# Two gathered tiles of x[src] fetched by SyncE, a row at a time by a number in a register

## The diff under test

`BY_ROWS = {23: 0, 47: 24}`: in groups 23 and 47 the last of the four `x[src]` tiles is no longer gathered by GpSimd. SyncE fetches it into a buffer of its own, `x_rows`: for each of the 128 rows it loads the row's number from `src_tab` into a register and starts one DMA of 512 bytes from `x` at that address. It does six rows (`PER_STEP`) at the head of each step of its list, for group 23 in steps 0 to 21 and for group 47 in steps 24 to 45. Step s is the one in which it stores group s - 4. TensorE waits for the rows as well before it turns these two groups. Some increments of semaphores that nobody waited for are dropped, which frees a semaphore for the rows.

```diff
+    BY_ROWS = {23: 0, 47: 24}
+    PER_STEP = 6
...
+        x_rows = early(D)
...
+        rows_in = sem("rows_in")
...
+        def by_rows(g, t):
+            return g in BY_ROWS and t == G - 1
...
+            def fetch_row(g, p):
+                i = g * G + G - 1
+                row = sp.value_load(src_tab[p:p + 1, i:i + 1], min_val=0, max_val=N - 1)
+                sp.dma_start(x_rows[p:p + 1, :], x[bass.ds(row, 1), :]).then_inc(rows_in, 16)
+
             load_attributes(0)
             for s in range(FIRST, GROUPS + 4):
+                for n, (g, begin) in enumerate(BY_ROWS.items()):
+                    if s == begin and n == 0:
+                        sp.wait_ge(lists_in, 96)
+                    if s == begin and n > 0:
+                        sp.wait_ge(xs_T, list(BY_ROWS)[n - 1] + 1)
+                    if begin <= s < begin + -(-P // PER_STEP):
+                        for p in range((s - begin) * PER_STEP, min(P, (s - begin + 1) * PER_STEP)):
+                            fetch_row(g, p)
...
                 for t, idx in enumerate(columns(src_tab, g)):
-                    gather(tile(xs[:, g % XS, :], t), x, idx).then_inc(got_src[g % XS], 16)
+                    if not by_rows(g, t):
+                        gather(tile(xs[:, g % XS, :], t), x, idx).then_inc(got_src[g % XS], 16)
...
             def turn_src(g):
-                pe.wait_ge(got_src[g % XS], use(g, XS) * 16 * G)
+                fewer = sum(1 for j in BY_ROWS if j <= g and j % XS == g % XS)
+                pe.wait_ge(got_src[g % XS], (use(g, XS) * G - fewer) * 16)
+                if g in BY_ROWS:
+                    pe.wait_ge(rows_in, 16 * P * (list(BY_ROWS).index(g) + 1))
                 for t in range(G):
-                    last = tr(bank[0][:, t * P:(t + 1) * P], tile(xs[:, g % XS, :], t), ident[:, :])
+                    rows = x_rows[:, :] if by_rows(g, t) else tile(xs[:, g % XS, :], t)
+                    last = tr(bank[0][:, t * P:(t + 1) * P], rows, ident[:, :])
                 last.then_inc(xs_T, 1)
...
-                v.tensor_copy(slot(z5[:, 1, :], 0), slot(run_max[:, g - 1, :], G)).then_inc(slot_max, 1)
+                v.tensor_copy(slot(z5[:, 1, :], 0), slot(run_max[:, g - 1, :], G))
```

More of the change, by code:

```diff
@@ L248, in gnn_kernel @@
         attr_mul, attr_sum = sem("attr_mul"), sem("attr_sum")
-        score_done, slot_max, max_done, fall_done, args_done = (
-            sem("score_done"), sem("slot_max"), sem("max_done"), sem("fall_done"), sem("args_done"))
+        score_done, max_done, fall_done, args_done = (
+            sem("score_done"), sem("max_done"), sem("fall_done"), sem("args_done"))
         exp_w = sem("exp_w")
-        slot_sum, sum_done, inv_done, share_done, hv_done = (
-            sem("slot_sum"), sem("sum_done"), sem("inv_done"), sem("share_done"), sem("hv_done"))
+        sum_done, inv_done, share_done, hv_done = (
+            sem("sum_done"), sem("inv_done"), sem("share_done"), sem("hv_done"))
         y_done, y_stats, var_done = sem("y_done"), sem("y_stats"), sem("var_done")
@@ L262, in gnn_kernel @@
         src_in = sems("src_in", SB)
-        reach_done, rows_mm, found_done, row_chain, row_done = (
-            sem("reach_done"), sem("rows_mm"), sem("found_done"), sem("row_chain"), sem("row_done"))
+        reach_done, rows_mm, found_done, row_done = (
+            sem("reach_done"), sem("rows_mm"), sem("found_done"), sem("row_done"))
         got_x1 = sems("got_x1", XS)
@@ L272, in gnn_kernel @@
         min_col, min_T, min_one, min_b = sem("min_col"), sem("min_T"), sem("min_one"), sem("min_b")
-        max_kept, exp_done, sum_spread, fall_done_p, sum_b, inv_ready = (
-            sem("max_kept"), sem("exp_done"), sem("sum_spread"), sem("fall_done_p"), sem("sum_b"), sem("inv_ready"))
+        exp_done, sum_spread, fall_done_p, sum_b, inv_ready = (
+            sem("exp_done"), sem("sum_spread"), sem("fall_done_p"), sem("sum_b"), sem("inv_ready"))
         first_applied, last_T, last_turned, last_h, last_kept = (
@@ L280, in gnn_kernel @@
             sem("e_y"), sem("e_stats"), sem("e_var"), sem("e_log"), sem("e_rstd"), sem("e_shift"), sem("e_applied"))
-        e_scat, agg_zero = sems("e_scat", YB), sem("agg_zero")
+        e_scat = sems("e_scat", YB)
         f_dve, f_pe, f_act, f_scat = sem("f_dve"), sem("f_pe"), sem("f_act"), sem("f_scat")
@@ L1118, in carry_sum @@
             def carry_sum(g):
-                v.tensor_copy(slot(e5[:, 1, :], 0), slot(run_sum[:, g - 1, :], G)).then_inc(slot_sum, 1)
+                v.tensor_copy(slot(e5[:, 1, :], 0), slot(run_sum[:, g - 1, :], G))
             def sums(g):
@@ L1400, in _ @@
             dve.wait_ge(late_stored[0], use(max(j for j in range(len(LATE)) if j % NO == 0), NO) * 16)
-            v.memset(agg[:, 1, (G - 1) * D:G * D], 0.0).then_inc(agg_zero, 1)
+            v.memset(agg[:, 1, (G - 1) * D:G * D], 0.0)
             dve.wait_ge(got_x1[END % XS], use(END, XS) * 16 * G - 16)
@@ L1413, in _ @@
             dve.wait_ge(min_col, 1)
-            v.tensor_scalar(max_p[:, :], min_p[:, :], -1.0, None, ALU.mult).then_inc(max_kept, 1)
+            v.tensor_scalar(max_p[:, :], min_p[:, :], -1.0, None, ALU.mult)
             dve.wait_ge(min_T, 1)
```

## The computation

```python
edge_index = stack([src, dst])
# layer 0 (8 heads): rows of x are gathered by src and by dst
Q, K, Vv = x[src] @ Wq + bq, x[dst] @ Wk + bk, x[dst] @ Wv + bv
scores = einsum("ehd,ehd->eh", Q, K) / sqrt(16) + edge_attr_64 @ Wb + bb
alpha = softmax of scores over the edges with the same dst
x = layernorm(x + segment_sum(alpha * Vv, dst) @ Wo + bo)
# layer 1: rows of the new x are gathered by src
h = x @ W
e = leaky_relu((h @ a1)[src] + (h @ a2)[dst]); att = softmax(e)   # over all edges
x = layernorm(x + segment_sum(att[:, None] * h[src], dst))
```

## The kernel as it stood

| | |
|---|---|
| time, median of 3 (us) | 1044.6 (1044.08 to 1051.03) |
| profiled execution: its time / span (us) | 1045.26 / 1043.5 |
| POOL busy | 760.1 us, 73%, 801 instructions |
| DVE busy | 805.9 us, 77% |
| ACT busy | 706.1 us, 68% |
| PE busy | 668.9 us, 64% |
| shares of the chain that ended last | POOL 32%, DVE 18%, issue 18%, ACT 14%, PE 11%, DMA 5%, SPq 1% |
| the first stage's gathers, L488, `xs` / `h_res`, 196 each | mean 952 / 958 ns busy |

### Its profile

How to read it: one execution, slowest core, us unless ns; L and a number is a source line. 1 busy time by engine, 2 the same in 40 slices (tenths; PEclk the granted TensorE clock), 3 DMA queues, 4 the chain that set the end, 5 groups by cost and what they waited for, 6 DMA issues and landing times.

```text
span 1043.5 us, 14623 instructions
## 1 busy us (share of the span) xinstructions
PE 668.9 (64%) x3273; PEld 454.0 (44%) x3273; DVE 805.9 (77%) x3718; ACT 706.1 (68%) x2038; POOL 760.1 (73%) x801
## 2 busy tenths in 40 slices
PE   0458777777778676888755656565766555555550
PEld 0246555555556555566544546554642111111110
DVE  4799999999989798988886767666548877777771
ACT  3669998999899898988624534444546666666661
POOL 6777777777777777777177777777736777777777
PEclk9989998999898897979858876878757877868885
DMA  6576786787976777764448887878743322332211
GB/s 190 173 234 196 223 280 203 218 278 246 293 224 205 258 217 217 235 199 147 147 132 282 253 280 256 258 257 267 237 138 90 97 86 87 95 87 85 86 56 34
DMA packets 82013, 196.90 MB, mean 189 GB/s; under 512 B 19814, under 2 KB 22005, under 8 KB 81916
## 3 DMA queue, kind: packets, MB, share of 16 engines
q1 hardware_dynamic: 56774, 148.35, 43.9%
q0 software_dynamic: 25152, 47.63, 16.3%
HBM read 122.71 MB, written 77.22 MB: 192 GB/s over the span
## 4 chain that ended last, share of the span: by engine, by line
POOL 32%; DVE 18%; issue 18%; ACT 14%; PE 11%; DMA 5%; SPq 1%; DVEq 1%; POOLq 0%; ACTq 0%
POOL xs L488 20%; POOL h_res L488 9%; ACT xsT L911 5%; DVE node_out L1424 4%; DVE nst L1442 4%; DMA xs<-x_all,row_tab 4%; ACT h_res L740 3%; POOL out_dram L492 2%; PE psum L560 2%; ACT yb L740 1%; DVE nmv L1450 1%; ACT logs L921 1%; DVE part L1429 1%; DMA node_in<-in_x 1%; PE psum L715 1%
## 5 line engine op out<-in xcount | busy, mean ns | idle before, releaser
L492 POOL DMA_INDIRECT out_dram<-yb,at_last x196 | 194.9, 994 | 75.8 <-issue 54.2
L488 POOL DMA_INDIRECT xs<-x_all,row_tab x196 | 186.8, 953 | 82.9 <-issue 80.4
L488 POOL DMA_INDIRECT xs<-in_x,src_tab x196 | 186.6, 952 | 61.8 <-issue 58.8
L488 POOL DMA_INDIRECT h_res<-in_x,dst_tab x196 | 187.8, 958 | 59.7 <-issue 59.7
L740 ACT ACTIVATE h_res<-node_in,shift,rstd 128x128 f32<-128x128 f32 (+1 forms) x392 | 155.8, 484 | 0.3 <-DVE shift L1196 0.3
L715 PE MATMUL psum<-node_out,ident_inv 128*128 128x512 f32 x98 | 74.5, 852 | 98.2 <-DVE node_out L1424 98.2
L889 ACT ACTIVATE xsT<-psum 128x512 f32<-128x512 f32 x48 | 28.7, 597 | 144.7 <-PE psum L695 144.4
L1424 DVE SCALAR_TENSOR_TENSOR node_out<-node_out,same_prev,xsT 128x128 f32<-128x128 f32 x196 | 68.6, 350 | 48.8 <-ACT xsT L911 36.6
L740 ACT ACTIVATE yb<-psum,shift,rstd 128x128 f32<-128x128 f32 x198 | 74.3, 454 | 28.4 <-DVE shift L1435 26.9
L695 PE MATMUL psum<-ident,xs 128*128 128x128 f32 x192 | 41.1, 353 | 70.6 <-DMA xs<-x_all,row_tab 70.4
L715 PEld LDWEIGHTS psum<-node_out,ident_inv 128*128 128x128 f32 x98 | 17.9, 226 | 156.7 <-DVE node_out L1424 156.5
(11 more groups left out here) (286 smaller groups left out, 1794.5 us busy)
## 6 DMA issues: line engine op xcount, KB each, us to landing
x1d_in<-x_all SPq DMA_DIRECT2D x98, 256.0 KB, 2.8
node_in<-in_x SPq DMA_DIRECT2D x48, 512.0 KB, 4.3
x_all<-h_res SPq DMA_DIRECT2D x48, 512.0 KB
out_dram<-node_out SPq DMA_DIRECT2D x48, 512.0 KB, 3.4
x_all<-yb SPq DMA_DIRECT2D x49, 256.0 KB, 2.4
src_b<-src_t SPq DMA_DIRECT2D x49, 256.0 KB, 7.2
node_in<-x_all SPq DMA_DIRECT2D x24, 512.0 KB, 5.7
h_res<-in_edge_attr SPq DMA_DIRECT2D x7, 784.0 KB
```

The lines of the kernel that those rows point to most:

```text
L488: return pool.indirect_dma_start(out=to, out_offset=None, in_=table, in_offset=bass.IndirectOffsetOnAxis(ap=idx, axis=0))
L492: return pool.indirect_dma_start(out=table, out_offset=bass.IndirectOffsetOnAxis(ap=idx, axis=0), in_=rows, in_offset=None, bounds_check=l ...
```

## Expected

GpSimd was taken to bound the first stage at 10.0 us a group. From 1044.6 us, 1.25 came off for group 23's gather, with nothing for group 47's or SyncE's added rows: 1043.4 us, range 1041.0 to 1049.0.

## Timing with the edit

The kernel now needs 3.8% more time.

| | before | after |
|---|---|---|
| time, median (us) | 1044.7 (1042.5 to 1051.0, 10 runs) | 1085.2 (1080.8 to 1089.6, 10 runs) |
| profiled execution: its time / span (us) | 1045.26 / 1043.5 | 1086.89 / 1085.2 |
| ratio after / before | | 1.0381, 95% interval 1.0353 to 1.0409 |

A forecast was written before the change was run, and what follows sets the result against it.

The forecast's parts named there:

- that the rows fit into SyncE's idle time: First stage, SyncE: six rows a step are free up to 1.0 us each, and keep the pace up to about 1.5.
- What one row costs SyncE: SyncE, 44 steps: one register load plus one small DMA, estimated from large DMA issues at 0.7 to 1.2 us a row.
- The step's own work: SyncE in the first stage: the issues a step has besides the six rows, taken as 1.1 us.
- The pace to be kept: First stage: GpSimd sets the pace with gathers every 1.25 us, 10.0 us for a group of eight.
- The way to the other side: SyncE's list sets the pace of 44 steps: 1.8 us a row, 84 us added, 1127 us; slower by over 1%: 0.16.
- The gain: GpSimd, first stage: leaving out group 23's gather saves 1.25 us; group 47's, behind the point where the chain leaves GpSimd, nothing.

## Afterwards

### Why the prediction was wrong

The prediction was 1043.4 us, within 1% of before; the kernel took 1085.2 us, 3.8% more.

**The main cause.** SyncE's list of instructions became longer than a step. In the steps that fetch rows it took 11.1 to 11.2 us, where the steps before took mostly 8.8 us in the first half of the stage and 10.0 on average in the second, and SyncE so became the pace of the pipeline. Its waiting up to 560 us fell from 407 to 53 us, VectorE's waiting for chunks of nodes, which SyncE loads, rose from 13.4 to 58.2 us, and the last store of the stage started 41.9 us later, which is the whole loss. The experiments show it from both sides. What SyncE needed on average for the rows of one step, and the time of the kernel (before: 1044.7 to 1045.3 us beside these runs) were:

| what SyncE does in a step | us a step, mean | kernel, us |
|---|---|---|
| the change: load and row DMA by turns, six rows | 8.9 | 1085.2 |
| six loads, then six row DMAs | 7.7 | 1052.2 |
| one tile only, three rows a step | 4.9 | 1043.1 |
| six loads, no row DMAs | 4.8 | 1042.3 |
| six row DMAs from fixed rows, no loads | 2.7 | 1042.2 |

To each comes the step's other work, about 2.1 us with the gaps between its instructions. The sum is over the 8.8 us of a short step only in the first two rows of the table. Neither instruction costs time by itself; their sum does, when it no longer fits the step.

**The step that failed: that the rows fit into SyncE's idle time.** The prediction's own numbers gave SyncE's list at most 6 x 1.2 + 1.1 = 8.3 us a step, and set against it a pace of 10.0 us. The list took 11.2 us. Both of its terms were too small, and the pace was too long for half of the steps. The list alone decides it: 8.3 us would have fitted the shorter pace of 8.8 as well, and 11.2 us do not fit 10.0. The next three parts take these one by one.

**What one row costs SyncE: undersized.** The prediction estimated 0.7 to 1.2 us, from the issues of large DMAs and a load of similar size. Measured: 0.50 us load, 0.15 us register arithmetic, 0.26 us DMA issue and some 0.3 us of checks, moves and gaps, 1.25 us in all. It missed one thing altogether: in most steps one or two of the first loads, behind the large DMA issues, took 0.7 to 2.2 us, which adds 1.3 us a step. With these, six rows are 7.5 + 1.3 = 8.8 us, or about 1.5 us a row. The Trainium skill has, in "Runtime: NRT & Kernel Launch", section "Instruction fetch mechanics", for registers loaded from HBM: "TENSOR_LOAD ldr is ~200 ns/register". Here the number comes from SBUF: the shortest load behind another load took 0.26 us; behind a row DMA the median was 0.51 us and the longest of all 2.2 us. The measurement decides.

**The step's own work: undersized.** The prediction took 1.1 us for it, from the three issues of one step. Every other step has a fourth of 0.43 us, and some have loads of edge attributes, two or three issues of 0.3 to 1.2 us each. From 83 to 263 us SyncE's plain DMAs in the trace before are 36.9 us for 20 steps, 1.8 us each. After, between the stores of groups 0 and 16, a step was 8.9 us for the rows, 1.9 for its other DMAs, 0.2 of gaps and 0.2 of waiting, 11.2 us in all. The step from which the prediction read SyncE's idle time was a long one, too: 10.4 us, with 6.0 + 3.2 = 9.2 us idle. Most steps of the first half were as this one, from the trace before:

```profile
108.57 0.32 SPq L410 DMA_DIRECT2D x_all<-yb  x1
112.13 0.33 SPq L366 DMA_DIRECT2D node_in<-in_x  x1
112.51 0.43 SPq L366 DMA_DIRECT2D x_all<-h_res  x1
112.98 0.43 SPq L366 DMA_DIRECT2D out_dram<-node_out  x1
117.42 0.32 SPq L410 DMA_DIRECT2D x_all<-yb  x1
```

This step is 8.8 us long, and SyncE is idle in it for 3.2 + 4.0 = 7.2 us (7.7 where the fourth issue is missing). Six rows, which took 8.9 us, do not fit in there.

**The pace to be kept: right for the second half alone.** The prediction took 10.0 us, eight gathers of 1.25 us, for all steps, and so let a row cost about 1.5 us before anything is late. GpSimd does work at that pace all the time, but at first the steps do not. GpSimd had issued the gathers of group 0 by 15 us and the group is stored only at 81.2 us; up to about group 21 most steps take 8.8 us and work off this lead. In the chain that ended last it is mostly TensorE, ScalarE and VectorE that hold the steps up to 177 us; there the chain passes to GpSimd, where it stays up to 437.7 us:

```profile
176.90 0.45 PE psum L551 x4
177.35 0.10 issue
177.44 0.94 POOL xs L488
```

From group 20 to 41 the steps take 10.0 us on average. With a pace of 8.8 us and 1.8 of own work, a row may cost (8.8 - 1.8) / 6 = 1.2 us; in the second half, where 10.0 us held, the limit is 1.4 us. The row was over both: with only the rows of group 47, in the second half, the kernel was 14.7 us slower, with only those of group 23, in the first, 8.5 us.

**The way to the other side: right in kind.** The prediction named SyncE's list as the pace of 44 steps as its strongest way to be slower, at 1.8 us a row and 84 us lost, with a chance of 0.16 for slower by over 1%. That is what happened, with about 1.5 us a row. The loss is 40 us: the stage was 55.5 us late at group 40 and 41.9 at its end, as the last steps, without rows, win part of it back. The row's own estimate, with its upper end at 1.2 us, had not earned so low a chance, as no row of the trace had a register load in it.

**The gain: small, and its cause open.** The prediction gave the gather of group 23, left out, 1.25 us and that of group 47 nothing, because the chain of waits leaves GpSimd between the two. Where the additions fitted the step, the kernel was faster by 0.2 to 0.25%: 2.6 us (1.1 to 4.1) with both gathers gone and only the loads in, 2.1 us (0.9 to 3.3) with only the gather of group 47 gone and three rows a step. That does not show what a gather is worth. With only the rows of group 47, at six a step, the stores of groups 0 to 19 came 1.6 us earlier than in the kernel before (252.3 against 253.9 us at group 19), long before any gather is left out or any row fetched. The change also drops some semaphore increments, and no run has that alone, so these or the spread between single traces can make up the gain as well.

### What to carry to other kernels

An engine that only issues is free up to the moment at which its list is as long as a step; then what it takes beyond that is added to each step, and only steps with room behind them win some of it back (here 55.5 us of lateness ended as 40 us). Before giving it work per item, add up its whole list for one step, control instructions, gaps and slow first loads included, and compare it with the shortest step that the pipeline runs, read from the timeline of something that happens once a step, not with the pace of the slowest engine. If it does not fit, spread the items over more steps (three rows a step instead of six took the loss of a tile from 14.7 us to none), or put register loads behind each other instead of between DMAs (33 of 40 us back here).

### What the runs showed of the hardware

- A load of SyncE from SBUF into a register took 0.27 us (median) behind another load and 0.51 us behind a DMA of one row. Behind large DMA issues one or two loads of a step took 0.7 to 2.2 us; what they took above 0.5 us each came to 55 us with row DMAs between the loads and to 55 us without. What the load waits for there is not shown.
- A DMA of 512 bytes with its address in a register took 0.26 us to issue between loads and 0.23 us behind another such DMA (medians); the stores and loads of whole groups and chunks mostly took 0.32 to 0.48 us.
- 256 DMAs of one row each, from fixed rows, spread over 44 steps beside the large ones, cost the kernel nothing (1042.15 us against 1045.26); nor did 128 of them with addresses in registers over 43 steps (1043.05 us against 1044.76).
- A row by a register load and a DMA took SyncE 1.25 us with the two by turns; a gather of 128 rows took GpSimd the same 1.25 us.
